# Routing the last four sequences of a decoder layer as two pairs, with other scatter groups and a barrier that does not drain GpSimd

**Profiler page.** One profiled execution on the slowest core, in us unless ns is written; L12 is line 12 of the kernel. 1 busy time (PEld: TensorE's weight loads), 2 busy tenths in 40 slices (PEclk: granted clock), 3 DMA queues, 4 the chain that ended last, 5 costly groups with the idle time before them and its releaser, 6 DMA issues. The chain is left out here.

```text
span 1265.8 us, 28065 instructions
## 1 busy us (share of the span) xinstructions
PE 1157.5 (91%) x9931; PEld 944.0 (75%) x9931; DVE 832.3 (66%) x2718; ACT 598.5 (47%) x1234; POOL 407.6 (32%) x352
## 2 busy tenths in 40 slices
PE   4899999999967999999999999999999628999995
PEld 2566667766655888888888888888888426899994
DVE  5788888888645677777677686776777432444442
ACT  2665667656522445545445455455545212444441
POOL 1134344343441022113224233133231521444443
PEclk9899999999976999999999999999999958999998
DMA  4899980000027877886867977877966369444442
GB/s 133 188 198 197 204 174 1 1 1 1 1 69 165 203 168 196 213 195 188 230 154 199 241 183 209 197 185 205 231 173 159 96 236 386 79 81 76 77 74 32
DMA packets 171453, 189.92 MB, mean 150 GB/s; under 512 B 56553, under 2 KB 158902, under 8 KB 171318
## 3 DMA queue, kind: packets, MB, share of 16 engines
q1 hardware_dynamic: 150806, 166.50, 53.1%
q0 software_dynamic: 12304, 14.10, 6.9%
q10 hardware_dynamic: 8208, 7.53, 2.2%
HBM read 123.66 MB, written 91.09 MB: 170 GB/s over the span
## 5 line engine op out<-in xcount | busy, mean ns | idle before, releaser
L1374 DVE CUSTOM_DVE_ANT_0 scored<-psum_c,bias_row 100x362 f32<-100x362 f32 x512 | 263.4, 534 | 89.6 <-PE psum_c L1031 80.0
L1220 ACT ACTIVATE probs<-psum_c 121x800 f32<-121x800 f32 (+1 forms) x192 | 160.9, 838 | 75.2 <-PE psum_c L1056 75.2
L1031 PE MATMUL psum_c<-keys,queries 96*100 96x362 f32 x512 | 177.1, 375 | 8.8 <-DMA queries<-query_turn 7.3
L1052 PE MATMUL psum_c<-queries,keys 96*121 96x256 f32 (+1 forms) x768 | 160.6, 290 | 0.0
L296 PE MATMUL psum_m<-u_t,w_in 128*128 128x400 f32 x320 | 129.0, 538 | 8.6 <-DVE acc L543 8.6
L2040 POOL DMA_INDIRECT out<-y,x x57 | 88.2, 1547 | 144.1 <-DMA out<-y,x 113.0
L1056 PE MATMUL psum_c<-shift,shift_w 116*121 116x400 f32 (+1 forms) x384 | 133.4, 348 | 0.8 <-DVE shift L1383 0.8
L1052 PEld LDWEIGHTS psum_c<-queries,keys 96*121 96x121 f32 (+1 forms) x768 | 129.9, 184 | 1.7
L1031 PEld LDWEIGHTS psum_c<-keys,queries 96*100 96x100 f32 x512 | 83.0, 167 | 47.2 <-DVE row_max L1374 27.2
L1293 POOL TENSOR_TENSOR ctx_lo<-ctx_raw,ctx_hi 128x724 fp32r<-128x724 f32 x32 | 55.9, 1748 | 170.6 <-ACT ctx_hi L1184 170.6
L543 DVE SCALAR_TENSOR_TENSOR acc<-psum_m,conv_w,acc 128x396 f32<-128x396 f32 x144 | 88.6, 625 | 25.8 <-ACT acc L408 22.1
(11 more groups left out here) (222 smaller groups left out, 2636.0 us busy)
## 6 DMA issues: line engine op xcount, KB each, us to landing
keys<-key_turn SPq DMA_DIRECT2D x96, 362.0 KB, 5.6
slot_scratch<-in_empty SPq DMA_DIRECT2D x3, 8643.0 KB, 94.1
w_f<-split_scratch SPq DMA_DIRECT2D x8, 2048.0 KB, 18.0
key_turn<-k_hi SPq DMA_DIRECT2D x32, 362.0 KB, 4.9
key_turn<-k_lo SPq DMA_DIRECT2D x32, 362.0 KB, 6.3
ctx_raw<-in_ctx_t SPq DMA_DIRECT2D x32, 361.0 KB, 6.4
queries<-query_turn SPq DMA_DIRECT2D x192, 50.0 KB, 6.2
ws_raw<-in_w SPq DMA_DIRECT2D x16, 512.0 KB, 6.8
```

The costliest lines, as they stand in the source:

```text
L1031: pe.matmul(psum[0:L, KV + (h + 1) % 2, 0:CP], queries[p][:, r, j * L:(j + 1) * L], keys[p][:, r, :], start=True, stop=True).then_inc(pe_m ...
L1052: pe.matmul(out[:, QW * j:QW * (j + 1)], keys[p][:, 2 * g + j, cols], queries[p][:, 2 * g + j, :], start=j == 0, stop=False)
L1220: act.activation(probs[pr][0:rows, c, :].rearrange("p (a b) -> p a b", b=2 * L), score_pairs(psum[0:rows, first:first + 2, :].rearrange("p ...
L1374: dve.tensor_tensor_reduce(out=scored[h % 2][:], in0=psum[0:L, KV + (h + 1) % 2, 0:CP], in1=bias_row[:], scale=1.0, scalar=-3e38, op0=ALU. ...
```

**Old kernel.**

| | before |
|---|---|
| time, median of 3 runs | 1264.16 us (1263.1 to 1266.99) |
| profiled execution, own time | 1267.57 us |
| profiled execution, span | 1265.8 us |
| TensorE busy, share of the span | 1157.5 us, 91% |
| VectorE busy | 832.3 us, 66% |
| ScalarE busy | 598.5 us, 47% |
| GpSimd busy | 407.6 us, 32% |
| mean granted TensorE clock | 0.958 |

**Reference program.**

```python
x = x + mamba2(layernorm(x))
x = x + xattn(layernorm(x), ctx, ctx, mask)

xf = layernorm(x).reshape(-1, 256)          # 3200 tokens
scores = xf @ Wg                            # 8 experts
topk_scores, topk_idx = top_k(scores, 2)
probs = softmax(topk_scores)
combine[n, topk_idx] = probs
h = silu(einsum('nc,ech->enh', xf, W1))
eo = einsum('enh,ehc->enc', h, W2)
x = x + einsum('ne,enc->nc', combine, eo)
```

**Patch.** The last four sequences form two groups of two (28 and 29, 30 and 31) instead of three and one. The first pair, group 7, is normalized, transposed, gated and ranked inside attention's last iteration and behind it; the second, group 8, is normalized at the end of attention and goes through the rest in the expert block. All eight scatters of group 5 stand in GpSimd's program for sequence 30, and all eight of group 6 stand between the two reciprocal roots of the last pairs. The block of attention is opened with an option by which GpSimd does not drain at its end.

```diff
-        block = ctx.enter_context(nc.Block())
+        block = ctx.enter_context(nc.Block(no_gpsimd_drain=True))
...
@@ tensor, sequence()
                     if g == 1 and not nxt:
                         routing.rank(pe, 6, psum[:, KV + 1, :])
+                    if g == 2 and not nxt:
+                        pe.wait_ge(routing.v_gate, 7)
+                        routing.turn(pe, 7, 0, psum[:, KV, :])
+                        pe.wait_ge(routing.v_rank, 7)
+                        routing.turn(pe, 7, 1, psum[:, KV + 1, :])
...
             o_transposes(*last, False)
+            pe.wait_ge(act_exp, STEPS * SEQS)
+            routing.gate(pe, 7, psum[:, SCORE, :])
             on_transposes(*last)
             project_out(*last)
-            for k in range(KD):
-                routing.turn(pe, 7, k, psum[:, SCORE + k, :])
-            routing.gate(pe, 7, psum[:, SCORE + 3, :])
+            routing.rank(pe, 7, psum[:, SCORE + 2, :])
@@ scalar
                 if not nxt:
                     routing.shares(act, 6)
+                    for k in range(KD):
+                        routing.turned_copy(act, 7, k, psum[:, KV + k, :])
                 o_copy(m, p)
...
             on_copy(SEQS // 2 - 1, 1)
-            for k in range(KD):
-                routing.turned_copy(act, 7, k, psum[:, SCORE + k, :])
+            routing.shares(act, 7)
@@ gpsimd, last sequence
-                    routing.scatter(pool, 5, range(3, UNITS))
-                    routing.scatter(pool, 6, range(0, 2))
                     routing.power(pool, 7)
-                    routing.scatter(pool, 6, range(2, 4))
+                    routing.scatter(pool, 6, range(UNITS))
                     routing.power(pool, 8)
-                    routing.scatter(pool, 6, range(4, UNITS))
@@ vector
                 routing.vector_early(dve, at(m, p), psum[:, O, :])
                 if not nxt:
+                    routing.normalize(dve, 7, x_res)
                     routing.gates_copy(dve, 6, psum[:, KV, :])
...
             normalize_o(*last)
-            routing.normalize(dve, 7, x_res)
+            routing.gates_copy(dve, 7, psum[:, SCORE, :])
+            routing.top(dve, 7)
             residual(*last)
             routing.statistics(dve, SEQS - 1, x_res, v_x2)
+            routing.ranks_copy(dve, 7, psum[:, SCORE + 2, :])
+            routing.positions(dve, 7)
             routing.normalize(dve, 8, x_res)
-            routing.gates_copy(dve, 7, psum[:, SCORE + 3, :])
@@ groups
-GROUPS_OF = [(n, QS) for n in range(0, SEQS - QS, QS)] + [(SEQS - QS, QS - 1), (SEQS - 1, 1)]
+GROUPS_OF = [(n, QS) for n in range(0, SEQS - QS, QS)] + [(SEQS - QS, QS // 2), (SEQS - QS // 2, QS // 2)]
@@ gpsimd_piece()
-        if q >= 0 and phase < 3:
+        if s == SEQS - 2:
+            self.scatter(pool, q, range(UNITS))
+        elif q >= 0 and phase < 3:
@@ expert block, tensor
-            routing.rank(pe, last - 1, psum[:, 4, :])
@@ expert block, scalar
-            routing.shares(act, last - 1)
@@ expert block, vector
-            routing.top(dve, last - 1)
-            routing.ranks_copy(dve, last - 1, psum[:, 4, :])
-            routing.positions(dve, last - 1)
```

**After the run.** Change in run time: -0.38%.

The changed kernel took 1260.21 us (median of 20 runs, 1256.59 to 1264.49), the kernel before 1265.32 us (median of 20 runs, 1260.34 to 1268.68): 5.1 us less, a ratio of 0.9962 with a 95% interval of 0.9950 to 0.9973. The profiled execution after spans 1259.9 us, that of before 1265.8 us.

The account below looks back on a forecast made before the run. At the seam between attention and experts, GpSimd's scatters and the barrier were taken as the bound. 4.3 us at the barrier plus 3.1 behind it, less perhaps 0.5, gave about 7 us: 1257.2 us, range 1254.0 to 1260.8.

Parts of the forecast that it names:

- VectorE's wait for the row buffer: Ahead of normalizing sequences 28 and 29: VectorE stands until about 992.5 us, until older scatters in the same row buffer land.
- The delay that it hands on to the scatters: At the end of attention: the eight scatters start about 0.6 us later than 996.80 us.
- the strongest way to the other side: The placed wait lasts much longer, holds VectorE and through the rank TensorE; attention's end slips over 8 us, time 1266 us.
- The opening of the expert block: At the barrier after attention: without GpSimd's drain it opens at 1010.1 us instead of 1014.4, 4.3 us gained.
- Behind the barrier: In the expert block: first four scatters start at once, not 3.3 us later; about 3.1 us saved, perhaps 0.5 lost.
- the 0.5 us for the weight loads: Behind the barrier: perhaps 0.5 us of the 3.1 us saved goes to contention with the weight loads.
- The expert stage: From the first expert block on: the stage keeps its length.

**Why the time fell by 5 us and not by 7.**

The change made the kernel 5.1 us faster, to 1260.2 us (ratio 0.9962, 0.9950 to 0.9973), where 1257.2 us was forecast. The main cause is GpSimd's drain at the barrier between attention and the experts. Before, every engine waited there for this drain: it lasted 10.6 us and ended at 1014.1 us, 8.8 us behind the last drain of another engine. In the changed kernel the expert block opened 4.9 us earlier, and from its opening to the first row load passed 17.0 us, against 17.8 before. With the drain put back into the changed kernel the block opened 3.5 us later and the time was 1263.2 us, against 1265.8 for the kernel before. With the drain alone left out of the old kernel it was 1259.2 us against 1265.8.

Of the 3.0 us between the forecast and the measured time, 1.2 us lie in the kernel before, which took 1264.2 us in the three runs that the forecast started from and 1265.3 in twenty. The rest is the gain: 5.1 us and not 7. The steps, one by one:

- **VectorE's wait for the row buffer**, in which the older scatters must land before the first pair is normalized, was forecast to end at 992.5 us, and did, at 992.50. The delay that it hands on to the scatters was forecast as 0.6 us and came to 0.4 us. The step was right, and the slip of over 8 us that was named as the strongest way to the other side did not come.
- **The opening of the expert block** was forecast 4.3 us earlier, at the end of a chain of eight scatters, the second root, the last normalization and the barrier. The chain was this one, link by link; the gain was 4.9 us, 0.6 us more than forecast.
- **Behind the barrier** a lead of 3.1 us of the scatters was forecast, of which 0.5 us would be lost to the weight loads: 2.6 us gained. The lead was 2.3 us, as the first scatter began 0.8 us behind the opening and the eight took 0.3 us longer, and 1.6 us of it were lost: the row loads came 5.58 us behind the last scatter, not 4.01. Only 0.75 us were left. This is the step that failed, and the term that it had wrong is the 0.5 us for the weight loads, which came to 1.6 us. It priced the scatters by GpSimd's issue, but behind the barrier two experts' weights (4 MB) fill the DMA engines, and the scatters' last packets passed 0.4 us behind the weights' (0.7 us before). With one expert's weights loaded ahead of the rows, not two, the last scatter ended at the same time and the row loads went out 2.76 us behind it; the kernel took 1259.7 us.
- **The expert stage** was taken as unchanged, and was: 233.6 us before and 233.5 us after from the first row load to the end.

So the row loads went out 4.9 + 0.75 = 5.7 us earlier, and the span ended 5.8 us earlier, both counted from the same scatter ahead of the seam. That the sum missed by no more is in part luck: the barrier gave 0.6 us more than forecast and the part behind it 1.9 us less.

The Trainium skill's page "DMA: Bandwidth & Descriptors", section "Queues, rings and completion order", says that each DMA engine takes turns between the queues that have work, a packet at a time. The trace fits this: from the last scatter's end to the first row load the weights' queue moved 288 packets in 48.6% of the engines' time and the scatters' queue 198 in 15.2%, side by side. The order from packet to packet is not read from it.

The two parts overlap, too. In the traces leaving out the drain alone brought the row loads forward by 6.7 us, the regrouping alone by 2.5 us, both together by 5.7 us and not 9.2. Part of the overlap is a new wait: the regrouping sets the second root behind eight scatters, so VectorE stands 2.87 us and the barrier again waits for GpSimd's work, by another way. With the root ahead of the last two scatters the block opened 2.1 us earlier and the row loads went out 2.0 us earlier, though the median time, 1260.7 us, does not show it. Whether the change is slower than leaving out the drain alone stays open: the intervals of the times overlap, and the granted clock differed between the profiles. In attention's tail it was 0.50 with the drain alone left out and 0.58 with the regrouping alone, against 1.00 before and after; from 28 to 68 us behind the first row load it was 0.96 with the drain alone left out, against 0.87 in the other three.

**What to carry to other kernels.**

A barrier that drains an engine can charge that engine's queue to every other engine, as it did here for 8.8 us; look which sequencer's drain ends last, and whether anything behind the barrier needs what it waits for, before tuning the work on either side of it. When transfers are to land earlier, look at what fills the DMA engines at that time, and not at when the issuing engine is done. After a wait is taken away, follow the chain that now ends last: here a small operation queued behind eight scatters took its place.

**What was not expected of the hardware.**

- Without the drain GpSimd's sequencer passes the barrier with work still queued on its engine: in the old kernel with the drain alone left out it signed at 1009.9 us with scatters running to 1013.2 us, and the next block's first scatter joined the queue without a gap.
- GpSimd's drain ended 4.6 to 4.7 us behind the last operation on the engine, whether that was a scatter (before) or a small root (the changed kernel with the drain put back), and 3.3 and 4.1 us behind the scatters' last packets. What it waits for is open.
- The time from the end of the last scatter on GpSimd to the row loads was 2.76 us where the weights had passed and 5.58 us where they filled the queues.
- In attention's tail TensorE's granted clock was 1.00 (2.4 GHz) before (1001.0 to 1004.8 us) and 0.50 (1.2 GHz) with the drain alone left out (1003.8 to 1010.1 us), though TensorE's work up to there is the same: in the 5.8 us ahead of it TensorE was busy 3.72 us in the one and 3.74 us in the other. The last four output matmuls took 1.11 and 2.03 us. With the regrouping alone the clock was 0.58 there (1000.8 to 1003.0 us) and these matmuls took 1.70 us, against 1.00 and 1.11 us in the whole change. What made it fall is open.
